# Normalisation, MLP and the normalisation behind it in one Block, with waits per chunk and shared PSUM banks

## The chip, the cores and the metric

One core of a Trainium2 chip. Its engines each run an instruction stream of their own and meet at semaphores: TensorE (PE, whose weight loads are listed apart as PEld), VectorE (DVE), ScalarE (ACT), GpSimd (POOL) and SyncE (SP). The metric is the device time of one execution in microseconds. Before the change it is 1927.45 us, the median of three runs (1926.4 to 1927.45).

## The reference, cut to what matters

The model is a chain: a two-block Swin transformer over 56 x 56 tokens of 64 channels, twelve layers of a small text recurrence, a Mamba block with its own MLP, and a mixture of experts. The change lies around the three MLPs. In the two Swin blocks, with t the token matrix:

```python
x = shortcut + h.reshape(B, H * W, C)
y = _layernorm(x, p['n2g'], p['n2b'])
y = jax.nn.gelu(y @ p['w1'].T + p['b1'], approximate=False)
return x + y @ p['w2'].T + p['b2']        # next block begins with _layernorm(x, n1g, n1b)
```

and behind the Mamba scan:

```python
y = _layer_norm(x + ssm, ln1_g, ln1_b)
ffn = gelu(gelu(y @ fc1_w.T + fc1_b) @ fc2_w.T + fc2_b)
return _layer_norm(y + ffn, ln2_g, ln2_b)
# then h = h + that, and _layernorm(h) goes into the experts
```

Each MLP widens 64 channels to 256 and comes back to 64. The third has a GELU outside the second product as well.

## The kernel before, in words

All tokens stand in SBUF as two tensors x and y of 128 partitions: two halves of 64 channels, 6336 columns, cut into 16 chunks of 396 (`CH`, `NCH`). A stage is a function that opens a Block: every engine enters it behind a barrier, runs the stream written for it, and leaves. So no instruction of a stage runs before the last one of the stage ahead, on whichever engine that is. Inside a Block the order on each engine is the written order, and semaphores that count up over the whole program tie the engines.

`crossed_norms` (lines 104 to 257) normalises chunk by chunk. An item is one chunk of one norm. PE centres it (line 178, into `xc`, a ring of six PSUM banks), ACT or DVE with POOL squares it (lines 231, 212 and 240), PE sums the squares (line 183, into `var`, two banks), ACT takes Ln and Exp (lines 227 and 222), DVE multiplies (line 198) and POOL applies gain and bias into the target (line 250). PE runs three items ahead with centring (`LAG`), ACT and DVE follow some items behind. With two norms at once the items alternate, the second norm five chunks behind the first; it reads what the first has added to x (lines 207 and 246).

`mlp` (lines 260 to 341) also goes by chunks. PE makes the two halves of the hidden layer (`first`, line 280, into `up`, four banks) and sums them into the output (`second`, line 292, into `down`, two banks), in the order first(c, 0), second(c-1, 0), first(c, 1), second(c-1, 1). ACT applies GELU (line 319) two at a time, and DVE adds the residual (line 338). With the outer GELU, ACT applies it (line 310) and DVE adds (line 334).

ACT holds one table of functions at a time: each norm loads the one with Ln and Exp at its start (line 216), each MLP the one with GELU (line 305).

Per Swin block the calls are attention, a norm, the MLP, and in the first block the norm of the next one. Behind Mamba come a norm, the third MLP, a Block with a single copy of a table `rank_all` on DVE (line 1927), and two norms at once. Between these stages there are six Block boundaries that the change touches: norm to MLP three times, MLP to norm once, and MLP to copy to norms.

Of the kernel before, what the change touches and what calls it, by code (L numbers as in the profile page):

```python
# [17 lines left out]
P = 128  # L18
# [6 lines left out]
CH = 396  # L25
# [77 lines left out]

def crossed_norms(core, *norms):

# [4 lines left out]
    nc = core.nc  # L110
    U = 4
    UX, UV, LAG = 6, 2, 3
    AHEAD = 5
    k = core.count_pass("crossed")
# [12 lines left out]
    def on_scalar(i):  # L127
        return i % 3 == 0
# [14 lines left out]
    with ExitStack() as ctx:  # L143
        xs = core.sb(ctx, f"cn{k}_xs", [P, U, CH])
        sq = core.sb(ctx, f"cn{k}_sq", [P, U, CH])
        lg = core.sb(ctx, f"cn{k}_lg", [P, U, CH])
        rs = core.sb(ctx, f"cn{k}_rs", [P, U, CH])
        sc = core.sb(ctx, f"cn{k}_sc", [P, U, CH])
        out = core.sb(ctx, f"cn{k}_out", [P, U, CH])
        xc = core.ps(ctx, f"cn{k}_xc", [P, UX, 512])  # L150
        var = core.ps(ctx, f"cn{k}_var", [P, UV, 512])

        def cols(t, c):
            return t[:, c * CH:(c + 1) * CH]

        with nc.Block() as block:
            @block.tensor
            def _(pe):
                for i in range(N + LAG):
                    v = i - LAG  # L160
                    if i < N:
                        norm, c = items[i]
                        pe.wait_ge(scaled, CREDIT + B + i + 1 - UX)
                        if norm is not norms[0]:
                            first = items.index((norms[0], c))
                            if norms[0].plus is not None:
                                pe.wait_ge(added, CREDIT + added_by[first])
                            else:
                                pe.wait_ge(normed, CREDIT + normed_by[first])
                    if v >= 0:  # L170
                        if on_scalar(v):
                            pe.wait_ge(scalar_squared, CREDIT + scalar_squares[v])
                        else:
                            pe.wait_ge(pool_squared, CREDIT + pool_squares[v])
                        pe.wait_ge(logged, CREDIT + B + v + 1 - UV)
                    for half in range(2):
                        if i < N:
                            m = pe.matmul(xc[halves[1 - half], i % UX, :CH], core.centre[halves[half], :],  # L178
                                          norm.src[halves[half], c * CH:(c + 1) * CH], start=True, stop=True)
                            if half:  # L180
                                m.then_inc(centre_mm, 1)
                        if v >= 0:
                            m = pe.matmul(var[halves[half], v % UV, :CH], core.ones64[halves[half], halves[half]],  # L183
                                          sq[halves[half], v % U, :], start=True, stop=True)
                            if half:
                                m.then_inc(var_mm, 1)

            @block.vector
            def _(dve):
                for i in range(N + 6):  # L190
                    v = i - 5
                    if 0 <= v < N:
                        norm, c = items[v]
                        dve.wait_ge(rstd, CREDIT + B + v + 1)
                        if norm.affine:
                            if v >= U and items[v - U][0].affine:
                                dve.wait_ge(normed, CREDIT + normed_by[v - U])
                            dve.tensor_tensor(sc[:, v % U, :], xc[:, v % UX, :CH], rs[:, v % U, :], ALU.mult).then_inc(scaled, 1)  # L198
                        else:
                            dve.tensor_tensor(cols(norm.dst, c), xc[:, v % UX, :CH], rs[:, v % U, :],  # L200
                                              ALU.mult).then_inc(scaled, 1)
                    v = i - 6
                    if 0 <= v < N and items[v][0].plus is not None:
                        norm, c = items[v]
                        dve.wait_ge(scaled, CREDIT + B + v + 1)
                        dve.wait_ge(added, CREDIT + added_by[v] - U)
                        dve.tensor_scalar(out[:, (added_by[v] - 1) % U, :], sc[:, v % U, :], norm.gamma, norm.beta, ALU.mult,
                                          ALU.add).then_inc(normed, 1)
                    if i < N and not on_scalar(i):
                        dve.wait_ge(centre_mm, CREDIT + B + i + 1)  # L210
                        dve.wait_ge(pool_squared, CREDIT + pool_squares[i] - (U - 1))
                        dve.tensor_copy(xs[:, (pool_squares[i] - 1) % U, :], xc[:, i % UX, :CH]).then_inc(copied, 1)  # L212
# [1896 lines left out]
```

## Time and profile before

| | us |
|---|---|
| median of three runs | 1927.45 |
| the profiled execution, its own time | 1928.96 |
| span of its trace | 1927.2 |
| busy PE / DVE / ACT / POOL | 1571.4 / 1369.3 / 1346.1 / 1274.2 |
| first norm ahead of an MLP and that MLP | in the stretch 305 to 392 |
| the second | in the stretch 670 to 748 |
| the third, with the two norms behind it | in the stretch 1525 to 1660 |

The trace gives start and length of each instruction. A line of the timeline merges instructions that follow each other closely (x12 is twelve of them), and the brackets tell how long the engine had been idle and who released it. The clock column is the TensorE clock granted, as a share of 2.4 GHz. A matmul of 396 columns in this data type shows as two instructions, so a PE group of the MLP (two matmuls) shows as x4. "PEq L156" as a releaser stands for the end of the Block ahead.

### The profile page before, as it was taken

The page shows a single profiled execution, that of the slowest core. Times are in us where ns is not written, and L with a number is a line of the kernel's source. Part 1 is how long each engine was busy: PE and PEld are TensorE (multiplying, and loading weights), DVE is VectorE, ACT ScalarE, POOL GpSimd, SP SyncE. Part 2 cuts the span into 40 slices and gives each one's busy share as a digit, 9 for nine tenths or more (in the row PEclk, how much of TensorE's full clock was granted, in tenths as well). Part 3 has the DMA queues.
Part 4 walks back from the last instruction along what each step waited for, and adds up shares of the span by engine and source line. Part 5 has one row for each costly group of instructions (what it writes and reads, how often), then busy time and mean ns, then how long its engine had stood idle before and what let it go on. Part 6 is the DMA issues. An engine that isn't in the chain of part 4 may idle for free. (4 is left out here: it accounts for less than half of the span.)

```text
span 1927.2 us, 44659 instructions
## 1 busy us (share of the span) xinstructions
PE 1571.4 (82%) x15704; PEld 625.1 (32%) x15704; DVE 1369.3 (71%) x1941; ACT 1346.1 (70%) x2676; POOL 1274.2 (66%) x1400
## 2 busy tenths in 40 slices
PE   7799997969999789767777777777766697799999
PEld 2355553326555423212222222222211122233332
DVE  5788895168888632889999999999999615612111
ACT  7688887668888675867766776766665477555555
POOL 5666574065676431699999999999998614444443
PEclk9799999989999998867767667776676699899999
DMA  2011100001010000566655556665555000122232
GB/s 80 13 23 21 21 16 2 1 5 26 19 21 19 7 1 1 120 142 140 134 122 120 122 129 133 136 133 126 120 120 119 23 1 0 35 61 67 67 70 46
DMA packets 94061, 123.30 MB, mean 64 GB/s; under 512 B 51040, under 2 KB 70816, under 8 KB 93600
## 3 DMA queue, kind: packets, MB, share of 16 engines
q1 hardware_dynamic: 93856, 120.58, 28.0%
q8 instruction: 127, 2.08, 0.5%
q14 instruction: 78, 0.64, 0.1%
HBM read 97.30 MB, written 17.23 MB: 59 GB/s over the span
## 5 line engine op out<-in xcount | busy, mean ns | idle before, releaser
L1507 POOL TENSOR_TENSOR mb_hc<-mb_hst,mb_crep 128x396 f32<-128x396 f32 x512 | 515.6, 1025 | 40.2 <-DVE mb_hst L1463 35.5
L1463 DVE TENSOR_TENSOR_SCAN mb_hst<-mb_da,mb_carry,mb_dr 128x396 f32<-128x396 f32 x448 | 514.4, 1149 | 0.0
L1327 ACT ACTIVATE mb_da<-mb_rep,a_t 128x396 f32<-128x396 f32 x512 | 304.8, 619 | 154.3 <-DVE mb_hst L1463 147.0
L1449 DVE TENSOR_TENSOR mb_dr<-mb_rep,mb_brep 128x396 f32<-128x396 f32 x512 | 336.5, 657 | 5.5 <-issue 5.5
L1277 PE MATMUL mb_ysum<-mb_hc,pack_mamba 128*32 128x396 f32 x1024 | 160.4, 710 | 108.9 <-POOL mb_hc L1507 108.3
L508 POOL TENSOR_TENSOR at_km<-at_kf,pack_base 128x784 f32<-128x784 f32 x128 | 195.7, 1534 | 69.7 <-ACT at_kf L744 69.7
L1710 ACT ACTIVATE me_hid<-me_ps,pack_moe 128x396 f32<-128x396 f32 x256 | 137.0, 587 | 122.1 <-PE me_ps L1644 122.1
L1698 POOL TENSOR_TENSOR me_xm<-y,me_spread 128x396 f32<-128x396 f32 x128 | 119.8, 937 | 137.5 <-PE me_ps L1644 122.5
L1265 PE MATMUL mb_brep<-mb_bc,pack_mamba 32*128 32x396 f32 x256 | 157.5, 704 | 31.3 <-DVE mb_dr L1449 30.6
L240 POOL TENSOR_TENSOR cn_sq<-cn_xs 128x396 f32<-128x396 f32 x82 | 69.4, 849 | 162.8 <-DVE cn_xs L212 162.2
L772 ACT ACTIVATE at_pt<-at_tp 98x512 f32<-98x512 f32 x256 | 137.6, 589 | 16.5 <-PE at_tp L620 15.9
L608 PE MATMUL at_scores<-at_km,at_qf 64*64 64x392 f32 x1024 | 117.6, 530 | 6.6 <-POOL at_km L508 5.0
L183 PE MATMUL cn_var<-cn_sq,pack_base 64*64 64x396 f32 x512 | 119.3, 552 | 2.8 <-ACT cn_lg L227 1.4
L1644 PE MATMUL me_ps<-me_xm,pack_moe 64*128 64x396 f32 x512 | 120.6, 548 | 0.2 <-POOL me_xm L1698 0.2
L1657 PE MATMUL me_ps<-me_hid,pack_moe 128*64 128x396 f32 x512 | 113.7, 524 | 0.0
L766 ACT ACTIVATE at_e<-at_e 128x784 f32<-128x784 f32 x128 | 110.1, 860 | 0.0
L620 PE MATMUL at_tp<-pack_base,at_e 64*98 64x64 f32 x2048 | 84.9, 223 | 20.6 <-ACT at_e L766 18.2
L178 PE MATMUL cn_xc<-x,pack_base 64*64 64x396 f32 x320 | 74.4, 552 | 33.3 <-DVE cn_sc L198 12.0
L1265 PEld LDWEIGHTS mb_brep<-mb_bc,pack_mamba 32*128 32x128 f32 x256 | 48.6, 235 | 149.0 <-issue 140.1
L1277 PEld LDWEIGHTS mb_ysum<-mb_hc,pack_mamba 128*32 128x32 f32 x1024 | 23.2, 125 | 223.0 <-POOL mb_hc L1507 215.4
L319 ACT ACTIVATE mlp_hid<-mlp_up,pack_swin 128x396 f32<-128x396 f32 x128 | 68.6, 586 | 38.5 <-PE mlp_down L292 37.2
L227 ACT ACTIVATE cn_lg<-cn_var,eps 128x396 f32<-128x396 f32 x128 | 74.4, 582 | 26.4 <-PE cn_var L183 25.8
(216 smaller groups left out, 3206.6 us busy)
## 6 DMA issues: line engine op xcount, KB each, us to landing
mb_rep<-dt_rows SPq DMA_DIRECT2D x128, 396.0 KB, 6.8
mb_crep<-c_rows SPq DMA_DIRECT2D x128, 198.0 KB, 8.6
dt_rows<-mb_dtu SPq DMA_DIRECT2D x32, 396.0 KB, 2.4
me_spread<-pick_rows SPq DMA_DIRECT2D x30, 396.0 KB, 5.2
at_xw<-at_xw SPq DMA_DIRECT2D x60, 98.0 KB, 2.6
out_dram<-me_tok SPq DMA_DIRECT2D x32, 99.0 KB
tx_w<-txt_w_dram SPq DMA_DIRECT2D x12, 129.0 KB, 2.4
pack_swin<-swin_dram SPq DMA_DIRECT2D x2, 649.5 KB, 5.6
```

The costliest lines, as they stand in the source:

```text
L183: m = pe.matmul(var[halves[half], v % UV, :CH], core.ones64[halves[half], halves[half]], sq[halves[half], v % U, :], start=True, stop=True)
L508: pool.tensor_tensor(km[:, j, 2 * q:2 * q + 2, :].rearrange("p w (h m) -> p w h m", m=WN), kf[:, j, 2 * q * WN:(2 * q + 2) * WN].rearrange ...
L772: act.activation(pt[:, q % 2, 0:8 * P].rearrange("p (w t n) -> p w t n", w=2, t=2)[:, :, part, :], tp[0:2 * WN, part, :].rearrange("p (w n ...
L1265: pe.matmul(brep[g4 % 2][:, :CH], p["sel_b"][:, nq, :], bc[:, k % BCB, :], start=True, stop=True).then_inc(b_mm, 1)
L1277: m = pe.matmul(ysum[32 * q:32 * q + 32, :CH], p["fold"], hc[:, (4 * g4 + q) % HCB, :], start=False, stop=(g4 % 4 == 3))
L1327: act.activation(da[:, g % DAB, :], rep[:, k % 2, w % 4, 0, :], ACT.Exp, scale=p["A"][:, w:w + 1]).then_inc(decay, 1)
L1449: dve.tensor_tensor(dr[g % DRB][:, :CH], rep[:, k % 2, w % 4, 1, :], brep[g4 % 2][:, :CH], ALU.mult).then_inc(driven, 1)
L1463: dve.tensor_tensor_scan(hst[:, g % HSB, :], da[:, g % DAB, :], dr[g % DRB][:, :CH], before, ALU.mult, ALU.add).then_inc(scanned, 1)
L1507: pool.tensor_tensor(hc[:, g % HCB, :], hst[:, g % HSB, :], crep[:, k % 2, w // 4, :], ALU.mult).then_inc(hc_done, 1)
L1644: m = pe.matmul(ps[UP[ex % 2][half]][:, :CH], p["w1"][halves[half], ex, :], xm[halves[half], g % XB, :], start=True, stop=True)
L1698: pool.tensor_tensor(xm[:, g % XB, :], xn[:, c * CH:(c + 1) * CH], spread[:, c % 2, ex, :], ALU.mult).then_inc(masked, 1)
L1710: act.activation(hid[:, ex % 4, half, :], ps[UP[ex % 2][half]][:, :CH], ACT.Gelu, bias=p["b1"][:, ex:ex + 1]).then_inc(gelued, 1)
```

## The change

The engine streams of a stage are no longer put into a Block by the stage itself. `norm_programs` and `mlp_programs` return the four streams, and `run` concatenates the streams of several stages, engine by engine, in one Block. `norms_around_mlp` does that for the norm, the MLP and, where there are any, the norms behind it.

The barrier's part is taken by waits per chunk: an up product waits until its chunk has been normed (`normed_by(c)`), and a centring of the norm behind waits until the MLP has written its chunk (`written_by(c)`). The MLP has no PSUM banks of its own now. It uses the six `xc` banks of the norm ahead: up in those of items 10 to 13 (banks 4, 5, 0, 1), down in those of items 14 and 15 (banks 2, 3), each from when DVE has multiplied that item (`scaled`). The norm behind takes them back in the order 0 to 5; items 2 and 3 therefore wait for chunks 14 and 15 to be written.

The table loads stay in the streams, now with no Block start ahead of them. The copy of `rank_all` moves from DVE, in a Block of its own, to POOL, which has nothing else to do in the third MLP. The arithmetic is unchanged, and so are the pieces of the loops.

```diff
+class NormTiles:
+    U, UX, UV = 4, 6, 2
...
+        self.xc = core.ps(ctx, f"cn{k}_xc", [P, self.UX, 512])
+        self.var = core.ps(ctx, f"cn{k}_var", [P, self.UV, 512])
...
+def run(nc, *stages):
+    with nc.Block() as block:
+        @block.tensor
+        def _(pe):
+            for stage in stages:
+                stage.tensor(pe)
...
+def norms_around_mlp(core, norm, mlp_args, norms_after=(), while_mlp=None):
+    with ExitStack() as ctx:
+        tiles = NormTiles(core, ctx)
+        first, normed_by = norm_programs(core, tiles, (norm,))
+        middle, written_by = mlp_programs(core, ctx, tiles, normed_by, *mlp_args)
+        if while_mlp is not None:
+            middle.gpsimd = while_mlp
+        stages = [first, middle]
+        if norms_after:
+            stages.append(norm_programs(core, tiles, norms_after, written_by)[0])
+        run(core.nc, *stages)
...
                 pe.wait_ge(scaled, CREDIT + B + i + 1 - UX)
+                if written_by is not None and norm is norms[0]:
+                    signal, count = written_by(max(c, NCH - 4 + i) if 2 <= i < 4 else c)
+                    pe.wait_ge(signal, count)
...
-        up = core.ps(ctx, f"mlp{k}_up", [P, 4, 512])
-        down = core.ps(ctx, f"mlp{k}_down", [P, 2, 512])
+    def up(n):
+        return tiles.xc[:, (NCH - 6 + n) % 6, :]
+    def down(n):
+        return tiles.xc[:, (NCH - 2 + n) % 6, :]
...
             pe.wait_ge(gelued, CREDIT + 4 * B + 4 * (c - 1) + 2 * h + 2)
+            if c == 0:
+                pe.wait_ge(scaled, all_scaled - 4 + 2 * h)
+            signal, count = normed_by(c)
+            pe.wait_ge(signal, count)
...
             if h == 0:
+                if c < 2:
+                    pe.wait_ge(scaled, all_scaled - 1 + c)
...
-                crossed_norms(core, Norm(x, y, sw["g2"], sw["n2"]))
-                mlp(core, y, sw["w1"], sw["b1"], sw["w2"], sw["b2"], x, x, False, True)
+                norms_around_mlp(core, Norm(x, y, sw["g2"], sw["n2"]),
+                                 (y, sw["w1"], sw["b1"], sw["w2"], sw["b2"], x, x, False, True), into_swin[i + 1:])
...
+            def copy_ranks(pool):
+                pool.wait_ge(moe_in, 16)
+                pool.tensor_copy(rank_all[:, :], moe["rank"]).then_inc(made, 1)
+            norms_around_mlp(core, Norm(y, y, p["ln1_g"], p["ln1_b"]),
+                             (y, p["fc1"], p["b_fc1"], p["fc2"], p["b_fc2"], y, y, True, False),
+                             (Norm(y, y, p["ln2_g"], p["ln2_b"], plus=x), Norm(x, y)), copy_ranks)
```

TensorE, end of the first norm ahead of an MLP and start of that MLP, before (cn1 is the norm, mlp0 the MLP, in brackets the semaphores waited for):

```order
L183 MATMUL cn1_var<-cn1_sq,pack_base 64x396 [waits cn_logged,cn_scalar_squared]
L183 MATMUL cn1_var<-cn1_sq,pack_base 64x396
L156 UNCONDITIONAL_BRANCH
L273 UNCONDITIONAL_BRANCH [waits barrier_Pool_Activation_PE_DVE_SP_release]
L280 MATMUL mlp0_up<-y,pack_swin0 128x396 [waits mlp_gelu]
L280 MATMUL mlp0_up<-y,pack_swin0 128x396
L280 MATMUL mlp0_up<-y,pack_swin0 128x396 [waits mlp_gelu]
L280 MATMUL mlp0_up<-y,pack_swin0 128x396
L280 MATMUL mlp0_up<-y,pack_swin0 128x396 [waits mlp_gelu]
L280 MATMUL mlp0_up<-y,pack_swin0 128x396
L292 MATMUL mlp0_down<-mlp0_hid,pack_swin0 64x396 [waits mlp_written,mlp_gelu]
L292 MATMUL mlp0_down<-mlp0_hid,pack_swin0 64x396
```

The same place now (line 344 is the up product, line 358 the down product, and both write into the norm's `xc`):

```order
L238 MATMUL cn1_var<-cn1_sq,pack_base 64x396 [waits cn_logged,cn_scalar_squared]
L238 MATMUL cn1_var<-cn1_sq,pack_base 64x396
L344 MATMUL cn1_xc<-y,pack_swin0 128x396 [waits cn_normed,cn_scaled,mlp_gelu]
L344 MATMUL cn1_xc<-y,pack_swin0 128x396
L344 MATMUL cn1_xc<-y,pack_swin0 128x396 [waits cn_normed,cn_scaled,mlp_gelu]
L344 MATMUL cn1_xc<-y,pack_swin0 128x396
L344 MATMUL cn1_xc<-y,pack_swin0 128x396 [waits cn_normed,mlp_gelu]
L344 MATMUL cn1_xc<-y,pack_swin0 128x396
L358 MATMUL cn1_xc<-mlp0_hid,pack_swin0 64x396 [waits mlp_written,cn_scaled,mlp_gelu]
L358 MATMUL cn1_xc<-mlp0_hid,pack_swin0 64x396
```

The two branches with the barrier are gone, and each up product waits for one semaphore more (cn_normed).

ScalarE at the same place, before:

```order
L227 ACTIVATE cn1_lg<-cn1_var,eps 128x396 [waits cn_rstd,cn_var]
L222 ACTIVATE cn1_rs<-cn1_lg 128x396 [waits cn_scaled,cn_logged]
L156 UNCONDITIONAL_BRANCH
L303 UNCONDITIONAL_BRANCH [waits barrier_Pool_Activation_PE_DVE_SP_release]
L305 ACT_TABLE_LOAD
L319 ACTIVATE mlp0_hid<-mlp0_up,pack_swin0 128x396 [waits mlp_down,mlp_up]
L319 ACTIVATE mlp0_hid<-mlp0_up,pack_swin0 128x396
```

And now:

```order
L280 ACTIVATE cn1_lg<-cn1_var,eps 128x396 [waits cn_rstd,cn_var]
L275 ACTIVATE cn1_rs<-cn1_lg 128x396 [waits cn_scaled,cn_logged]
L370 ACT_TABLE_LOAD
L384 ACTIVATE mlp0_hid<-cn1_xc,pack_swin0 128x396 [waits mlp_down,mlp_up]
L384 ACTIVATE mlp0_hid<-cn1_xc,pack_swin0 128x396
```

The table load stands directly behind the last Exp.

TensorE, end of the first MLP and start of the norm behind it, before:

```order
L292 MATMUL mlp0_down<-mlp0_hid,pack_swin0 64x396 [waits mlp_gelu]
L292 MATMUL mlp0_down<-mlp0_hid,pack_swin0 64x396
L272 UNCONDITIONAL_BRANCH
L157 UNCONDITIONAL_BRANCH [waits barrier_Pool_Activation_PE_DVE_SP_release]
L178 MATMUL cn2_xc<-x,pack_base 64x396 [waits cn_scaled]
L178 MATMUL cn2_xc<-x,pack_base 64x396
L178 MATMUL cn2_xc<-x,pack_base 64x396 [waits cn_scaled]
```

And now:

```order
L358 MATMUL cn1_xc<-mlp0_hid,pack_swin0 64x396 [waits mlp_gelu]
L358 MATMUL cn1_xc<-mlp0_hid,pack_swin0 64x396
L233 MATMUL cn1_xc<-x,pack_base 64x396 [waits mlp_written,cn_scaled]
L233 MATMUL cn1_xc<-x,pack_base 64x396
L233 MATMUL cn1_xc<-x,pack_base 64x396 [waits mlp_written,cn_scaled]
L233 MATMUL cn1_xc<-x,pack_base 64x396
L233 MATMUL cn1_xc<-x,pack_base 64x396 [waits mlp_written,cn_scaled]
```

The centring of the first chunks stands directly behind the last down product.

## Rows read from the trace of the kernel before

**Rows 1.** Busy time by stretch: us, then each engine, granted clock, DMA share, GB/s.

```profile
337.00:392.00 55.00, 54.08 (x254) 16.04 (x250) 9.65 (x16) 34.40 (x65) 0.00 (x0) 0.98 0.00 1
```

**Rows 2.** Timeline, first norm to MLP: start, length, engine, line, operation, idle before.

```profile
331.65 0.88 PE L183 MATMUL cn_var<-cn_sq,pack_base 64*64 64x396 f32 x4 [0.34 <-ACT cn_lg L227]
...
332.10 0.57 DVE L198 TENSOR_TENSOR cn_sc<-cn_xc,cn_rs 128x396 f32<-128x396 f32 x1 [0.48 <-ACT cn_rs L222]
...
333.62 0.53 ACT L222 ACTIVATE cn_rs<-cn_lg 128x396 f32<-128x396 f32 x1
...
334.86 0.67 POOL L250 TENSOR_SCALAR y<-cn_sc,pack_swin 128x396 f32<-128x396 f32 x1 [0.37 <-DVE cn_sc L198]
...
335.84 1.28 ACT L305 ACT_TABLE_LOAD   x1 [1.69 <-PEq L156]
...
335.88 4.06 PE L280 MATMUL mlp_up<-y,pack_swin 64*128 64x396 f32 x12 [3.35 <-PEq L156]
...
337.50 1.07 ACT L319 ACTIVATE mlp_hid<-mlp_up,pack_swin 128x396 f32<-128x396 f32 x2 [0.38 <-PE mlp_up L280]
...
339.87 0.89 PE L292 MATMUL mlp_down<-mlp_hid,pack_swin 128*64 128x396 f32 x4
```

**Rows 3.** Timeline, steady MLP, TensorE; then the separate semaphore instructions of line 290.

```profile
379.37 0.94 PE L280 MATMUL mlp_up<-y,pack_swin 64*128 64x396 f32 x4
...
380.23 0.89 PE L292 MATMUL mlp_down<-mlp_hid,pack_swin 128*64 128x396 f32 x4
...
381.05 0.94 PE L280 MATMUL mlp_up<-y,pack_swin 64*128 64x396 f32 x4
...
381.92 0.89 PE L292 MATMUL mlp_down<-mlp_hid,pack_swin 128*64 128x396 f32 x4
...
L290 PEldq EVENT_SEMAPHORE  x32: 51/51/51, 338.6 to 742.5; - x32
```

**Rows 4.** Timeline, first MLP to the norm behind it.

```profile
389.64 1.07 ACT L319 ACTIVATE mlp_hid<-mlp_up,pack_swin 128x396 f32<-128x396 f32 x2 [0.61 <-PE mlp_down L292]
...
390.76 0.89 PE L292 MATMUL mlp_down<-mlp_hid,pack_swin 128*64 128x396 f32 x4 [0.57 <-ACT mlp_hid L319]
...
391.80 0.63 DVE L338 SCALAR_TENSOR_TENSOR x<-mlp_down,pack_swin,x 128x396 f32 x1 [1.49 <-PE mlp_down L292]
...
392.71 1.28 ACT L216 ACT_TABLE_LOAD   x1 [2.01 <-PEq L272]
...
392.75 2.21 PE L178 MATMUL cn_xc<-x,pack_base 64*64 64x396 f32 x12 [1.11 <-PEq L272]
```

**Rows 5.** Groups by line, ScalarE's table loads: busy, mean ns, idle before and releaser.

```profile
L305 ACT ACT_TABLE_LOAD x3 | 3.8, 1283 | 5.1 <-PEq L156 5.1
...
L1349 ACT ACT_TABLE_LOAD x16 | 20.5, 1283 | 0.3
```

**Rows 6.** Timeline, third norm to MLP.

```profile
1546.20 0.53 ACT L222 ACTIVATE cn_rs<-cn_lg 128x396 f32<-128x396 f32 x1
...
1550.19 1.07 ACT L319 ACTIVATE mlp_hid<-mlp_up,pack_mamba 128x396 f32<-128x396 f32 x2 [0.48 <-PE mlp_up L280]
...
1552.93 1.59 PE L292 MATMUL mlp_down<-mlp_hid,pack_mamba 128*64 128x396 f32 x4
```

**Rows 7.** Timeline, third MLP to the two norms behind it.

```profile
1606.65 0.89 PE L292 MATMUL mlp_down<-mlp_hid,pack_mamba 128*64 128x396 f32 x4 [1.07 <-ACT mlp_hid L319]
...
1607.59 0.59 ACT L310 ACTIVATE mlp_out<-mlp_down,pack_mamba 128x396 f32<-128x396 f32 x1 [0.99 <-PE mlp_down L292]
...
1608.33 0.57 DVE L334 TENSOR_TENSOR y<-y,mlp_out 128x396 f32 x1 [1.98 <-ACT mlp_out L310]
...
1609.77 3.25 PE L178 MATMUL cn_xc<-y,pack_base 64*64 64x396 f32 x9 [2.24 <-PEq L1923]
...
1614.13 0.59 ACT L227 ACTIVATE cn_lg<-cn_var,eps 128x396 f32<-128x396 f32 x1 [2.24 <-PE cn_var L183]
```

**Rows 8.** Busy time of a short stretch, columns as in rows 1.

```profile
335.80:337.20 1.40, 1.32 (x5) 0.83 (x7) 0.00 (x0) 1.28 (x1) 0.00 (x0) 0.58 0.00 0
```

More of the change, by code:

```diff
@@ new lines, in gpsimd @@
+    def gpsimd(pool):
+        for i in range(N + 5):
+            if i < N and not on_scalar(i):
+                xs_c = xs[:, (pool_squares[i] - 1) % U, :]
+                pool.wait_ge(copied, CREDIT + pool_squares[i])
+                pool.wait_ge(var_mm, CREDIT + B + i + 1 - U)
+                pool.tensor_tensor(sq[:, i % U, :], xs_c, xs_c, ALU.mult).then_inc(pool_squared, 1)
+            v = i - 5
+            if v >= 0 and items[v][0].affine:
+                norm, c = items[v]
+                if norm.plus is not None:
+                    pool.wait_ge(normed, CREDIT + normed_by[v])
+                    pool.tensor_tensor(cols(norm.plus, c), cols(norm.plus, c), out[:, (added_by[v] - 1) % U, :],
+                                       ALU.add).then_inc(added, 1)
+                else:
+                    pool.wait_ge(scaled, CREDIT + B + v + 1)
+                    pool.tensor_scalar(cols(norm.dst, c), sc[:, v % U, :], norm.gamma, norm.beta, ALU.mult,
+                                       ALU.add).then_inc(normed, 1)
@@ new lines, in scalar, with close, body @@
+    def scalar(act):
+        act.preload_act_table(ACT.Gelu)
+        def close(c, j):
+            act.wait_ge(down_mm, CREDIT + 2 * B + 2 * c + 2)
+            act.wait_ge(written, CREDIT + B + c + 1 - 2)
+            act.activation(out[:, j, :], down(j)[:, :CH], ACT.Gelu, bias=b2).then_inc(closed, 1)
+        def body(i):
+            for j in range(2):
+                c = i * 2 + j
+                for h in range(2):
+                    act.wait_ge(up_mm, CREDIT + 2 * B + 2 * c + h + 1)
+                    act.wait_ge(down_mm, CREDIT + 2 * B + 2 * (c - 1) + h + 1)
+                    for half in range(2):
+                        act.activation(hid[:, 2 * h + half, :], up(2 * h + half)[:, :CH], ACT.Gelu,
+                                       bias=b1[:, h:h + 1]).then_inc(gelued, 1)
+                    if h == 0 and outer_gelu and not (isinstance(c, int) and c == 0):
+                        close(c - 1, 1 - j)
+        peeled(act, NCH // 2, body)
+        if outer_gelu:
+            close(NCH - 1, 1)
```

344 lines of the change are left out of this document (153 added, 191 removed).

## The prediction

> **What bounds the kernel now.** I read the page first. No engine is busy over 82% of the span, and the stages stand one behind the other, so what an edit gives is read at the boundary that it touches. Then the stretches of the MLP: in the first one TensorE is busy 54.08 of 55.00 us and ScalarE 34.40 [rows 1]. So the MLP itself is bound by TensorE, and a group of two matmuls (x4 in the rows) follows the last one by 0.86 or 0.82 us [rows 3]. The change does not shorten that. Last the timeline around the boundaries, engine by engine. At the end of a norm TensorE finishes its last sums at 331.65 + 0.88 = 332.53. ScalarE's last Exp ends at 333.62 + 0.53 = 334.15, and GpSimd's last write at 334.86 + 0.67 = 335.53, which is what the barrier waits for. Only then ScalarE loads its GELU table (335.84) and TensorE starts (335.88) [rows 2]. At the end of the MLP it is the other way round: TensorE and ScalarE are done at 391.65 and 390.71, and VectorE's last add ends at 392.43 [rows 4]. Each boundary is a drain and a refill, and the work of the next stage that needs only early chunks stands behind the last chunk.
>
> **Norm to MLP, three times.** In the new order ScalarE's table load follows its last Exp with no wait: 334.15 to 335.45, a load being 1.28 us. TensorE has put up(0,0) and up(0,1) into the gap behind 332.53 (two groups at about 0.7 us, so to 333.9; the banks of items 10 to 13 are free by then, since VectorE has multiplied item 13 at 332.10 + 0.57 = 332.67). So the first GELU starts at 335.45, not at 337.50: 2.05 us earlier, of which 1.69 is the wait ahead of the load and 0.38 the wait for the first product [rows 2]. The three boundaries are alike: the three loads of line 305 stood idle 5.1 us together [rows 5]. For the third I get 1546.20 + 0.53 + 1.30 = 1548.03 against 1550.19, so 2.15 us [rows 6].
>
> What follows is TensorE's, and there the clock decides. Before, the granted clock was 0.58 just behind the boundary (the lower of the two levels, 1.2 GHz, for most of it), after 3.35 us of idle TensorE [rows 2, 8]. Behind an idle of 2.24 us nine instructions took 3.25 us, 0.36 each [rows 7], and behind an idle of 1.11 us twelve took 2.21 us, 0.18 each [rows 4]: the lower level there, the higher one here. In the new order TensorE idles from about 333.9 until the first two GELUs are done, 335.45 + 1.07 = 336.5, so 2.6 us. That lies above the case that fell and below 3.35, but a run of matmuls now stands just ahead of the gap. If the clock falls, the next two groups (up(1,0), down(0,0)) take 1.5 to 1.6 us each, as the slow group of [rows 6] did (1.59 where the same form takes 0.89 at the high level), so 1.4 us more. Before, the group ahead of the first down product took 339.87 - 338.57 = 1.30 where 0.87 is the steady pace, so 0.4 of that was paid there already. So a Swin boundary gives 2.05 - 1.4 + 0.4 = 1.05 us with a fall and 2.05 + 0.4 = 2.45 without. I take 1.6, just below the middle since both longer idles fell. If the fall reaches a third group, 0.4 is left. At the third boundary the kernel before was slow through its first down product [rows 6], so there is nothing more to lose: 2.15 with a fall, 2.15 + 1.4 = 3.55 without, and I take 2.5.
>
> **MLP to norm.** At the first MLP TensorE can centre chunk 0 directly behind its last down product, 391.65 against 392.75: 1.1 us. ScalarE's load ends at 390.71 + 1.30 = 392.01 against 392.71 + 1.28 = 393.99, and its first Square then waits for the product of chunk 0 (391.65 + 4 x 0.18 = 392.4), so 1.6 us. The wait of item 3 for chunk 15 is over at 392.43, when TensorE still centres chunks 1 and 2. The first sums need both engines, and TensorE has three items to centre ahead of them, so I take 1.2 of 1.1 to 1.6 [rows 4].
>
> At the third MLP the gap is wider, since the copy of the ranks has its Block too: TensorE ends at 1607.54 and starts at 1609.77, at the low level [rows 7]. New: chunks 0 to 2 at 0.18 an instruction from 1607.54 to about 1609.7; the last add is done at 1608.90, so item 3 does not wait for it; ScalarE's load ends at 1607.59 + 0.59 + 1.30 = 1609.48, Square ends half a microsecond later, and eight instructions at 0.18 bring the first Ln to about 1611.5. It stood at 1614.13: 2.6 us. If the clock falls here too, 0.7 of it is lost; if VectorE's and GpSimd's squares set the pace, it is 0.6 more. Range 1.9 to 3.2 [rows 7]. The copy itself costs nothing: GpSimd has no other work in the MLP (0.00 us in rows 1), and nobody waits for it before the experts.
>
> **Waits that are added.** Each up product waits for one semaphore more (cn_normed), 96 in the three MLPs. It is long raised for all but the first items. What such a wait costs shows in the down products: those of one half wait for one semaphore, those of the other for two, and the second is an instruction of its own, 51 ns, 16 per MLP. Yet the two kinds of down group follow their up group after 0.86 and 0.87 us [rows 3]. The sequencer works ahead under the matmuls that still run. I take zero. The bounds are a gain of nothing and 96 x 0.051 = 4.9 us. The waits on mlp_written in the norm stand where TensorE is not the last; zero as well, and what they cost without that cover is 32 x 0.051 = 1.6 us. The shared banks add no wait inside the loop, as up still has four and down two. Behind them queued on TensorE is all of the MLP, which is why the first ones matter: they need items 11 and 13 multiplied, and 13 is at 332.67 [rows 2], before up(0,1) can start.
>
> **The sum.** 1.6 + 1.6 + 2.5 + 1.2 + 2.6 = 9.5 us. The bounds of the terms add to 0.4 + 0.4 + 2.15 + 1.1 + 1.9 = 6.0 and 2.45 + 2.45 + 3.55 + 1.6 + 3.2 = 13.3. The profiled execution took 1928.96 us (span 1927.2 and 1.76 around it), so it would take 1919.5. The median of the runs lies 1.5 us under that execution, so I predict 1918.0.
>
> **Rivals.**
> (a) The added waits are not hidden on up products: 4.9 us come back, gain 4.6, 1922.9. For it: the up products have no second wait now, so no row shows one there. Against it: the down rows above. 8%.
> (b) The load does not move up. ScalarE stood idle 1.69 and 2.01 us ahead of its loads [rows 2, 4], and if part of that were the engine emptying itself and not the barrier, it would stay behind the last Exp. With all of 1.69 kept, the norm-to-MLP boundaries give 0.4 each; at the two others the load ends 1.69 later than worked out above, which leaves 0.3 and 0.9: 2.4 us in all. With half of it kept it is 9.5 - 5 x 0.85 = 5.3. I put it between, at a gain of 3.5 and 1924.0. Against it: line 1349's sixteen loads stand inside a stream behind activations, with 0.3 us of idle for all of them together [rows 5]. 5%. The Trainium skill (ScalarE: Activation LUTs, What ACT_TABLE_LOAD costs) states this case: a load of about 1283 ns and a drain of about 1380 ns with every switch. The trace has its 1283 and shows no drain between those activations and the load; by the rule's 1.38 at each boundary the sum would be an estimated 4 us.
> (c) Slower: the second wait keeps an up group's weight load from being made under the matmuls ahead. A group takes 0.86 us of which the matmuls are 4 x 0.18 = 0.72 [rows 3, 4]; the other 0.14 is what already stands open when the form changes. Once more as much for each up group is 13.4 us for 96, and less the gain of 9.5 the kernel takes 1931.4. It decides from 9.5 / 96 = 0.10 us per up group on. Against it again the down rows, whose pace does not see their second wait. 4%.
> (d) The change does not do what it says: something keeps the engines together at the boundary, such as a bank that is not free. The order shows no barrier left, and each bank is free at the times above. Gain about 0 to 2, 1926.5. 3%.
>
> **How the numbers follow.** Forecast 80%, (a) 8, (b) 5, (c) 4, (d) 3. 0.2% is 3.9 us, about what a measurement of this kernel can tell from no change; so faster means under 1923.6. The forecast's whole range lies there (1914.2 to 1921.5), most of (a) and some of (b): 88%. Within 0.2%: the rest of (a) and (b), and (d): 8%. Slower: 4%. The range for 8 in 10 takes in the forecast's bounds and (a): 1913.5 to 1923.0.
>
> **What would show it.** In the profile after: the GELU load within 0.1 us behind the last Exp, with no idle ahead of it in the groups; the first two up groups ahead of that load on TensorE; the clock in the 3 us behind the first GELUs, near 0.5 or near 1; a steady up-to-down pace of still 0.86 and 0.82 us, where (a) would show 0.87 to 0.91 after each down group and (c) 0.95 or more; the first centring within 0.1 us of the last down product; the first Ln of the last pair of norms 2.6 us nearer to the last outer GELU. The prediction is wrong if the pace inside the MLP moves, or if the stages between (attention, scan, experts) change their length by over 1 us.

## The result and the profile after

The changed kernel takes 1919.27 us (median of 7 runs, 1916.92 to 1924.07). The kernel before took 1929.24 us in the same timing (7 runs, 1926.4 to 1935.21). The ratio is 0.9949 with a 95% interval of 0.9936 to 0.9963, so 9.8 us faster, 7.1 to 12.3. The prediction was 9.5 us and 1918.0. The time lies 1.3 us above the forecast although the gain does not lie below it, because the kernel before stood at 1929.24 here and at 1927.45 when the forecast was made. The profiled execution took 1918.13 us, its span is 1916.3 us.

The timeline of the first boundary from norm to MLP, after the change (the columns as in rows 2; the up product is line 344 now, the down product line 358, and both write into cn_xc):

```profile
332.95 1.60 PE L344 MATMUL cn_xc<-y,pack_swin 64*128 64x396 f32 x8
...
334.11 0.53 ACT L275 ACTIVATE cn_rs<-cn_lg 128x396 f32<-128x396 f32 x1
...
334.66 1.28 ACT L370 ACT_TABLE_LOAD   x1
...
335.96 2.03 ACT L384 ACTIVATE mlp_hid<-cn_xc,pack_swin 128x396 f32<-128x396 f32 x4
...
337.08 1.69 PE L344 MATMUL cn_xc<-y,pack_swin 64*128 64x396 f32 x4 [2.53 <-ACT mlp_hid L384]
...
338.71 1.59 PE L358 MATMUL cn_xc<-mlp_hid,pack_swin 128*64 128x396 f32 x4
...
341.09 0.89 PE L358 MATMUL cn_xc<-mlp_hid,pack_swin 128*64 128x396 f32 x4
```

Two up groups stand behind the norm's last sums on TensorE, at 332.95, ahead of the table load. The load starts at 334.66, 0.02 us behind the last Exp, where it had waited 1.69 us [rows 2]. The GELUs of two groups follow in one row (x4). Then TensorE had idled 2.53 us, and the next two groups take 1.6 us each. The group of ScalarE's loads shows that the wait is gone at all three MLPs (0.1 us of idle together, 5.1 in rows 5):

```profile
L370 ACT ACT_TABLE_LOAD x3 | 3.8, 1283 | 0.1
```

The clock behind that gap, at the first MLP and at the third (columns as in rows 1, the granted clock third from the end):

```profile
337.00:340.00 3.00, 2.92 (x8) 0.80 (x8) 0.00 (x0) 0.99 (x3) 0.00 (x0) 0.50 0.00 0
...
1546.60:1550.00 3.40, 3.38 (x18) 1.02 (x18) 0.00 (x0) 2.00 (x4) 0.00 (x0) 1.00 0.02 5
```

At the first it fell to 0.50, the lower level of 1.2 GHz, for 3 us. At the third it stayed at 1.00. Inside the MLP the pace has not moved, 0.87 and 0.81 us from group to group, as in rows 3:

```profile
385.63 0.94 PE L344 MATMUL cn_xc<-y,pack_swin 64*128 64x396 f32 x4
...
386.50 0.89 PE L358 MATMUL cn_xc<-mlp_hid,pack_swin 128*64 128x396 f32 x4
...
387.31 0.94 PE L344 MATMUL cn_xc<-y,pack_swin 64*128 64x396 f32 x4
```

The boundary from the first MLP to the norm behind it:

```profile
389.17 1.07 ACT L384 ACTIVATE mlp_hid<-cn_xc,pack_swin 128x396 f32<-128x396 f32 x2 [0.61 <-PE cn_xc L358]
...
390.26 1.28 ACT L269 ACT_TABLE_LOAD   x1
...
391.11 1.88 PE L233 MATMUL cn_xc<-x,pack_base 64*64 64x396 f32 x10
...
392.04 0.50 ACT L284 ACTIVATE cn_sq<-cn_xc 128x396 f32<-128x396 f32 x1 [0.50 <-PE cn_xc L233]
```

The load follows the last GELU at once. The first centring stands at 391.11, directly behind the last down product, and the first Square waits 0.50 us for it. Last the third MLP, its start and its end:

```profile
1543.65 0.53 ACT L275 ACTIVATE cn_rs<-cn_lg 128x396 f32<-128x396 f32 x1
...
1545.49 2.03 ACT L384 ACTIVATE mlp_hid<-cn_xc,pack_mamba 128x396 f32<-128x396 f32 x4
...
1546.62 0.94 PE L344 MATMUL cn_xc<-y,pack_mamba 64*128 64x396 f32 x4 [2.53 <-ACT mlp_hid L384]
...
1547.48 0.89 PE L358 MATMUL cn_xc<-mlp_hid,pack_mamba 128*64 128x396 f32 x4
...
1601.29 2.21 PE L233 MATMUL cn_xc<-y,pack_base 64*64 64x396 f32 x12
...
1601.41 0.59 ACT L375 ACTIVATE mlp_out<-cn_xc,pack_mamba 128x396 f32<-128x396 f32 x1 [0.99 <-PE cn_xc L358]
...
1602.01 1.28 ACT L269 ACT_TABLE_LOAD   x1
...
1605.04 0.59 ACT L280 ACTIVATE cn_lg<-cn_var,eps 128x396 f32<-128x396 f32 x1 [1.23 <-PE cn_var L238]
```

The first groups behind the third MLP's GELUs run at the high level (0.94 and 0.89 us where they take 1.69 and 1.59 at the first MLP). So do the first centrings at its end: twelve instructions in 2.21 us, where nine had taken 3.25 [rows 7]. The first Ln comes 3.63 us behind the start of the last outer GELU; it was 6.54.

The span is now cut at instructions on ScalarE that both kernels have, worked out from the timelines. E is the start of the last Exp of a norm. G is the start of the last row of GELUs of a Swin MLP (the last two), or of the last outer GELU of the third. Each column is one execution:

| stretch | before | after | gain |
|---|---|---|---|
| start to the last activation of the first attention | 309.45 | 309.94 | -0.49 |
| from there to E of the first norm ahead of an MLP | 24.17 | 24.17 | 0.00 |
| **E to G, first MLP** | 56.02 | 55.06 | 0.96 |
| **G to E, first MLP to norm** | 23.60 | 22.50 | 1.10 |
| second attention | 250.72 | 251.44 | -0.72 |
| to E of the second norm ahead of an MLP | 24.91 | 25.88 | -0.97 |
| **E to G, second MLP** | 55.93 | 55.10 | 0.83 |
| Mamba | 776.60 | 774.83 | 1.77 |
| to E of the third norm ahead of an MLP | 24.80 | 24.73 | 0.07 |
| **E to G, third MLP** | 61.39 | 57.76 | 3.63 |
| **G to E, third MLP to the two norms** | 51.41 | 48.55 | 2.86 |
| experts, to the end | 268.20 | 266.34 | 1.86 |

The five stretches that the change touches give 9.4 us. The others give 1.5 us with no edit in them. Together that is the 10.9 us between the two spans. The 9.8 us of the timing are nearer to the 9.4.

### The profile page after: what moved, and what is told of

It is laid out like the page before. It is cut to its first block and busy times, and to the rows that moved or that the text cites. A ratio compares the mean times of both kernels' runs of the same rounds, so it can differ in the third digit from the quotient of the medians.

```text
span 1916.3 us, 44721 instructions
## 1 busy us (share of the span) xinstructions
PE 1572.9 (82%) x15704; PEld 624.1 (33%) x15704; DVE 1368.9 (71%) x1940; ACT 1345.5 (70%) x2676; POOL 1274.5 (67%) x1401
## 5 line engine op out<-in xcount | busy, mean ns | idle before, releaser
L1532 DVE TENSOR_TENSOR_SCAN mb_hst<-mb_da,mb_carry,mb_dr 128x396 f32<-128x396 f32 x448 | 455.9, 1018 | 0.0
L1518 DVE TENSOR_TENSOR mb_dr<-mb_rep,mb_brep 128x396 f32<-128x396 f32 x512 | 278.3, 544 | 6.7 <-issue 6.7
L384 ACT ACTIVATE mlp_hid<-cn_xc,pack_swin 128x396 f32<-128x396 f32 x128 | 68.3, 587 | 40.3 <-PE cn_xc L358 40.3
```

Source lines behind the costliest of these rows:

```text
L1518: dve.tensor_tensor(dr[g % DRB][:, :CH], rep[:, k % 2, w % 4, 1, :], brep[g4 % 2][:, :CH], ALU.mult).then_inc(driven, 1)
L1532: dve.tensor_tensor_scan(hst[:, g % HSB, :], da[:, g % DAB, :], dr[g % DRB][:, :CH], before, ALU.mult, ALU.add).then_inc(scanned, 1)
```

## The experiments

Each run was timed side by side with the kernel before, on the same chip. The first four share one timing, the next four another, the last three a third. The gain is what the ratio takes off the median of before in that timing.

| run | what it is | ratio (95%) | gain, us |
|---|---|---|---|
| e1_front | norm and MLP joined, norms behind apart | 0.9952 (0.9935 to 0.9969) | 9.3 (6.0 to 12.6) |
| e2_back | MLP and norms behind joined, norm ahead apart | 0.9972 (0.996 to 0.9985) | 5.4 (2.9 to 7.7) |
| e3_ranks | before, without the copy's Block | 0.9991 (0.9979 to 1.0003) | 1.7 (-0.6 to 4.1) |
| e4_waits | changed, 336 more waits | 0.9937 (0.9925 to 0.9949) | 12.2 (9.9 to 14.5) |
| e8_after | changed, unedited | 0.9955 (0.9941 to 0.9968) | 8.7 (6.2 to 11.4) |
| e5_fill | changed, six fillers in the gap | 0.9949 (0.9935 to 0.9962) | 9.8 (7.3 to 12.5) |
| e6_fill2 | e5 and six more in the last norms | 0.9947 (0.9934 to 0.9961) | 10.2 (7.5 to 12.7) |
| e7_all | changed, up products wait for the whole norm | 0.997 (0.9959 to 0.9981) | 5.8 (3.7 to 7.9) |
| e11_after | changed, unedited | 0.9938 (0.9924 to 0.9951) | 12.0 (9.5 to 14.7) |
| e9_fill3 | as e5, three fillers | 0.9922 (0.9908 to 0.9936) | 15.1 (12.4 to 17.8) |
| e10_fill33 | as e6, three and three | 0.9922 (0.9908 to 0.9937) | 15.1 (12.2 to 17.8) |

e8 and e11 are the changed kernel again:

> The changed kernel once more, unedited, on the chip of the next three and in their rounds, as the measure for them: 9.8 us faster than before by the first timing (interval 7.1 to 12.3), 9.4 by the boundaries in the profiles. All theories expect 9 to 10.5.

> The changed kernel, unedited, on the chip of the next two and in their rounds, as the measure for them. Two timings gave 9.8 and 8.7 us faster than before; all theories expect 8 to 10.5.

Measured 1919.66 and 1919.56 us; the gain of e11, 12.0, is above what was expected, and there it was the kernel before that was slower. The kernel before moved more from timing to timing (1929.24, 1932.32, 1928.75, 1931.56) than the changed one, so I also compare medians of the changed kernel and of its variants directly.

The stretches of the table above, in the profile of each run (again one execution each):

| stretch | before | after | e8 | e11 | e1 | e2 | e3 | e4 | e7 | e5 | e6 | e9 | e10 |
|---|---|---|---|---|---|---|---|---|---|---|---|---|---|
| E to G, first MLP | 56.02 | 55.06 | 55.05 | 53.59 | 55.19 | 56.25 | 56.02 | 53.60 | 55.82 | 54.78 | 54.77 | 53.59 | 53.60 |
| G to E behind it | 23.60 | 22.50 | 22.50 | 22.50 | 23.85 | 22.50 | 23.60 | 22.67 | 22.50 | 22.49 | 22.51 | 22.52 | 22.52 |
| E to G, second MLP | 55.93 | 55.10 | 55.07 | 55.19 | 55.19 | 56.15 | 55.89 | 55.05 | 55.78 | 54.78 | 54.77 | 53.59 | 53.60 |
| E to G, third MLP | 61.39 | 57.76 | 57.76 | 57.75 | 57.76 | 61.64 | 60.17 | 57.79 | 59.69 | 58.94 | 58.97 | 57.79 | 57.79 |
| G to E behind it | 51.41 | 48.55 | 48.58 | 48.56 | 51.25 | 48.64 | 47.68 | 48.64 | 46.43 | 47.70 | 48.55 | 48.70 | 48.55 |

**Only norm and MLP joined (e1).**

```diff
-        stages = [first, middle]
-        if norms_after:
-            stages.append(norm_programs(core, tiles, norms_after, written_by)[0])
-        run(core.nc, *stages)
+        run(core.nc, first, middle)
+        if norms_after:
+            run(core.nc, norm_programs(core, tiles, norms_after, written_by)[0])
```

> Norm and MLP share a Block, the norms behind them have their own; the rank copy stays on GpSimd in the MLP. Theory: the gain sits at the boundaries and adds up. From the two profiles the three norm-to-MLP boundaries gave 0.96, 0.83 and 3.63 us, 5.4 together, and the Block of the rank copy held 0.84 us between the last add and the next Block; so 5.9 to 6.3 us faster than before, with no idle ahead of the GELU loads and 2.0 us of idle ahead of the table load of the norm behind the first MLP. Rival 1: the boundaries only pay together, because the gain is TensorE's clock, which this kernel meets in another phase; then between 3 and 8 with no relation to 5.4. Rival 2: part of the 9.8 us came from the stages between (the profiles differ there by 1.5 us with no edit in them); then this kernel is under 4.5 us faster.

Measured: 9.3 us faster (6.0 to 12.6), more than expected, and rival 2 (under 4.5) is out. Its six runs fall into 1918 (two) and 1923 to 1926 us (four), and the profiled one was of the slower kind. The timing does not tell the theory from rival 1. The stretches do: the three MLPs stand at 55.19, 55.19 and 57.76, within 0.13 us of the changed kernel, so the boundaries from norm to MLP pay without the ones behind. The stretch behind the third MLP gained 0.16 us although the copy's Block is gone. The load's line there in the kernel before, then the timeline in e1:

```profile
1609.74 1.28 ACT L216 ACT_TABLE_LOAD   x1 [1.56 <-PEq L1923]
...
1607.33 1.28 ACT L268 ACT_TABLE_LOAD   x1 [1.01 <-PEq L126]
...
1607.52 3.52 PE L232 MATMUL cn_xc<-y,pack_base 64*64 64x396 f32 x9 [1.84 <-PEq L126]
```

Idle ahead of the load is 1.01 us where it was 1.56 us, but TensorE's first nine instructions take 3.52 us, at the low level. What the Block gave was mostly lost to the clock: the first Ln stands 6.42 us behind the last outer GELU's start, where it was 6.54.

**Only MLP and norms joined (e2).**

```diff
-        stages = [first, middle]
+        run(core.nc, first)
+        stages = [middle]
```

> The norm ahead of each MLP has a Block of its own again, MLP and norms behind share one. Theory: only the two MLP-to-norm boundaries pay, 1.10 and 2.86 us by the profiles (the latter with the rank copy's Block in it), 4.0 us faster than before; first Ln of the last pair of norms about 3.6 us behind the start of the last outer GELU where it was 6.5. Rival 1: the clock behind the third MLP falls without the earlier boundaries moved, then 2.5 to 3.2 us only. Rival 2: gain from the stages between, then over 5.5 us here too.

Measured: 5.4 us faster (2.9 to 7.7). The expected 4.0 lies inside, and so do both rivals, so the timing does not tell them apart. The stretches behind the MLPs are 22.50 and 48.64, those of the changed kernel, and the first Ln stands 3.63 us behind the last outer GELU's start as there, which speaks against rival 1. The three MLPs are back at 56.25, 56.15 and 61.64, within 0.25 us of before. With e1 this shows that the two kinds of boundary pay separately, each in its own stretch. The medians of that timing agree roughly: the joined kernel with more waits (e4, below, 1919.48) is 6.0 us under e2 and 4.8 under e1, where the stretches give 5.4 for the boundaries ahead of the MLPs and 4.0 for those behind.

**Only the copy's Block removed (e3, the edit against the kernel before).**

```diff
+                @block.gpsimd
+                def _(pool):
+                    while_mlp(pool)
...
-            with nc.Block() as block:
-                @block.vector
-                def _(dve):
-                    dve.wait_ge(moe_in, 16)
-                    dve.tensor_copy(rank_all[:, :], moe["rank"]).then_inc(made, 1)
```

> The kernel before, with all its barriers but the one of the rank copy, which moves to GpSimd in the third MLP. Theory: the Block goes from 1608.90 to 1609.74, of which one barrier of 0.3 us stays, so 0.5 us faster than before; and TensorE's idle there shrinks from 2.24 to about 1.7 us, so that the clock may hold and 1.3 us more be gained: 0.5 to 1.8. Rival: the Block was hidden (the table load can start no sooner), 0.0.

Measured: 1.7 us faster (-0.6 to 4.1), no difference that these runs can tell. Its profile is of the fastest of its twelve executions (1922.77 us; they reach to 1933.88), so it shows what can happen and not what usually does. It is the case that the expectation named:

```profile
1607.16 1.28 ACT L216 ACT_TABLE_LOAD   x1 [1.01 <-PEq L272]
...
1607.19 2.21 PE L178 MATMUL cn_xc<-y,pack_base 64*64 64x396 f32 x12 [1.69 <-PEq L272]
```

TensorE idled 1.69 us in place of 2.24, and the clock stayed up (twelve in 2.21 us). The first Ln came 4.59 us behind the last outer GELU's start in place of 6.54: 1.95 us, near the 1.8 of the expectation's upper end. The stretch took 47.68, 3.7 us under before; the rest fell later in the two norms, with no edit there. The edit at this place is the same as in e1, at an idle of 1.69 and 1.84 us, once with the high level and once with the low one. A barrier less has no fixed price here.

The same profile shows something about the kernel before. Up to the third MLP e3 is that kernel, and its third norm-to-MLP boundary went otherwise than in rows 6:

```profile
1547.63 4.07 PE L280 MATMUL mlp_up<-y,pack_mamba 64*128 64x396 f32 x12 [3.35 <-PEq L156]
...
1551.63 0.89 PE L292 MATMUL mlp_down<-mlp_hid,pack_mamba 128*64 128x396 f32 x4
```

The first down product took 0.89 us and not 1.59, behind the same idle of 3.35 us, and the stretch 60.17 and not 61.39 (e2, with the Block at this place too, has 61.64). So how long the low level lasts behind this boundary also differs between executions, and it is worth 1.2 us of the kernel before.

**More waits on up products (e4).**

```diff
             pe.wait_ge(signal, count)
+            if c >= 2:
+                for name in ("cn_logged", "cn_rstd", "cn_var", "cn_scaled"):
+                    pe.wait_ge(s(name), all_scaled)
```

> The changed kernel, and each up product from chunk 2 on (84 groups) waits for four more semaphores that have long been raised. Theory: such waits are worked off under the matmuls that still run, so within 1 us of the changed kernel (9 to 10 us faster than before) and the pace of up and down groups still 0.82 and 0.86 us. Rival (a) of the prediction: each wait costs 51 ns in the open, 336 of them 17 us, so 7 us slower than before and an up group 0.2 us later behind its down group. In between: the sequencer hides some two or three of them and 1 to 8 us come out.

Measured: 1919.48 us, inside the changed kernel's 1919.27 to 1919.66 (from other timings; the unedited kernel was not in this one). The 336 waits cost nothing that shows. The clock behind the gap of the first MLP in its profile, then the first groups there and three of the steady part:

```profile
338.00:340.00 2.00, 2.00 (x12) 0.50 (x9) 0.00 (x0) 1.05 (x3) 0.00 (x0) 1.00 0.00 0
...
337.70 0.94 PE L347 MATMUL cn_xc<-y,pack_swin 64*128 64x396 f32 x4 [2.54 <-ACT mlp_hid L387]
...
338.57 0.89 PE L361 MATMUL cn_xc<-mlp_hid,pack_swin 128*64 128x396 f32 x4
...
376.38 0.94 PE L347 MATMUL cn_xc<-y,pack_swin 64*128 64x396 f32 x4
...
377.25 0.89 PE L361 MATMUL cn_xc<-mlp_hid,pack_swin 128*64 128x396 f32 x4
...
378.06 0.94 PE L347 MATMUL cn_xc<-y,pack_swin 64*128 64x396 f32 x4
```

The pace is 0.87 and 0.81 us with five waits per up group beside the one for GELU. Rival (a) of the prediction is out, and so is (c): a weight load held back by waits would show here more than in the changed kernel. The profile shows one thing more that was not looked for. At the first MLP the clock did not fall, though TensorE had idled 2.54 us, as long as in the changed kernel, and the stretch is 53.60. It is not the waits that do this: e11 is the changed kernel unedited and has 53.59 there, against 55.06 and 55.05 in the two other profiles of it. Whether the clock falls in that gap differs between executions, and it is worth 1.46 us (55.06 - 53.60).

**Six fillers in the gap (e5), and six more (e6).**

```diff
+            if c == 1:
+                pe.wait_ge(s("cn_logged"), all_scaled - 1)
+                for _ in range(6):
+                    pe.matmul(tiles.var[:, 0, :CH], w1[halves[0], 0, :], src[halves[0], :CH], start=True, stop=True)
```

e6 has in addition, ahead of item 6 of the last two norms:

```diff
+                if written_by is not None and len(norms) == 2 and i == 6:
+                    for _ in range(6):
+                        pe.matmul(xc[halves[0], 0, :CH], core.centre[halves[1], :], norms[0].src[halves[1], :CH],
+                                  start=True, stop=True)
```

> The changed kernel with six matmuls whose product nobody reads (into a free var bank) ahead of the third up group of each MLP, in the gap in which TensorE waits for the first GELUs. Theory: at the two Swin boundaries the clock fell in that gap, and two groups took 1.62 and 1.52 us where 0.86 and 0.82 are the pace, so 1.45 us each; the six fill 2.0 of 2.5 us, the clock holds, and the kernel is 2.5 to 3 us faster than the changed one; in the trace up(1,0) and down(0,0) at 0.94 and 0.89 in all three MLPs. Rival: the clock falls anyway or the slow groups are off the path that sets the end, then 0; or the filler runs past the GELUs, up to 0.5 us lost at each.

> As the one with fillers in the MLP gaps, and six more ahead of the first item of the second of the last two norms, where TensorE idles 3.2 us and then runs at the low level for 3.2 us. Theory: the first item of that norm gets its sums some 0.7 us sooner, but from there ScalarE and VectorE set the pace, and the slow matmuls cost 1 to 1.5 us in all; so 1 to 1.5 us faster than with the first fillers alone. Rival: TensorE is not late behind that gap, since items wait for VectorE (the centring waits for cn_sc longest in that stretch); then 0.0 to 0.3.

Measured: 1920.27 and 1918.55 us, neither told apart from the changed kernel's 1919.66 in that timing. The theory missed for both. Line 366 is the filler:

```profile
336.33 3.82 PE L366 MATMUL cn_var<-y,pack_swin 64*128 64x396 f32 x11
...
339.99 0.49 PE L366 MATMUL cn_var<-y,pack_swin 64*128 64x396 f32 x1
...
337.90 2.03 ACT L388 ACTIVATE mlp_hid<-cn_xc,pack_swin 128x396 f32<-128x396 f32 x4
...
341.07 0.89 PE L358 MATMUL cn_xc<-mlp_hid,pack_swin 128*64 128x396 f32 x4
...
338.00:340.00 2.00, 2.00 (x9) 1.24 (x9) 0.00 (x0) 1.94 (x4) 0.00 (x0) 1.00 0.00 0
```

The clock held, 1.00. But the twelve filler instructions follow each other after 0.33 us ((3.82 - 0.49 for the last) / 10), where those of the two up groups do after 0.16 ((1.60 - 0.49) / 7). The fillers all use the same 64 rows of the array, and the up products alternate between the halves. That these run side by side is a reading that fits and was not tested; the fillers also all write one PSUM bank, which the up products do not, and no run separates the two. The last filler ended at 339.99 + 0.49 = 340.48, 1.5 us behind the GELUs that TensorE waits for (337.90 + 1.07 = 338.97). The down product started 5.02 us behind the last Exp's start where it is 3.84 when the clock holds without fillers (e4), so 1.2 us were lost to them. That is the third possibility of the expectation, the filler that runs past the GELUs, at more than the 0.5 us it gave. Against the changed kernel each Swin MLP gained 0.3 us, since there the clock had fallen, and the third, where it had not, lost 1.2. In e6 the second fillers ran past their gap too: the Ln behind them waited 3.51 us for its sums, 2.93 in the changed kernel, and the last stretch stayed at 48.55.

**Three fillers (e9), and three more (e10).** The same edits with `range(3)`.

> The fillers of the MLP gap cut from six matmuls to three. With six the granted clock stayed at 1.00, but twelve instructions took 3.9 us (0.33 each, since they all use the same 64 rows of the array and do not run side by side as the up products of two halves do), 2 us past the GELUs. Theory: three take 2.0 us and end ahead of them, the clock holds, and both Swin MLPs come down from 55.1 us (last Exp to last GELU) to 53.6, the value of the run with more waits, in whose profile the clock did not fall; the third stays at 57.8; 2.5 to 3 us faster than the changed kernel. Rival: half the array in use is not enough to hold the clock over this shorter stretch, then 55.1 and no gain. Second rival: the clock holds here and falls somewhere else instead, so that the boundaries gain 3 us and the whole less than 1.

> As the one before, and three fillers in TensorE's idle of 3.2 us in the last two norms. Theory: the 20 instructions behind it run at the high level; that stretch of norms (last outer GELU to last Exp) comes down from 48.6 to about 47.5, and the kernel is 1 us faster than with the first fillers alone. Rival: VectorE and ScalarE set the pace there and 48.4 or more comes out.

Measured: e9 takes 1915.83 us (1913.4 to 1917.77), e11_after in the same timing 1919.56 (1917.23 to 1921.49). The ratios to before are 0.9922 and 0.9938, so 3.7 us by the medians and 3.1 by the ratios, where 2.5 to 3 were expected. The intervals of the two ratios overlap a little; all three medians of the changed kernel lie 3.4 us or more above, and e10, with the same fillers in the MLPs, repeats the time. In the timeline and in the window behind it:

```profile
334.43 2.15 PE L366 MATMUL cn_var<-y,pack_swin 64*128 64x396 f32 x6
...
336.01 2.04 ACT L388 ACTIVATE mlp_hid<-cn_xc,pack_swin 128x396 f32<-128x396 f32 x4
...
337.13 0.94 PE L344 MATMUL cn_xc<-y,pack_swin 64*128 64x396 f32 x4 [0.55 <-ACT mlp_hid L388]
...
337.00:340.00 3.00, 2.87 (x14) 1.00 (x16) 0.00 (x0) 2.05 (x5) 0.00 (x0) 1.00 0.01 3
```

The fillers end at 336.58, ahead of the GELUs; TensorE idles 0.55 us in place of 2.53, the clock is 1.00, and the group is 0.94. Both Swin MLPs are at 53.59 or 53.60, in e9 and in e10: four of four. In the five profiles of joined kernels without fillers (after, e8, e11, e4, e1) eight of the ten are at 55.05 to 55.19 and two at 53.6. The third MLP, whose clock held anyway, stays at 57.79. Since the whole kernel gained what the two boundaries did (2 x 1.5 us), the second rival, a fall elsewhere in exchange, is out. This is the version that beats both kernels, 15.1 us faster than before (12.4 to 17.8).

The second fillers gained nothing: e10 takes 1915.75 us, and its stretch behind the third MLP is 48.55, where it is 48.70 in e9 and 48.55 in the changed kernel. Line 221 is the filler:

```profile
1604.03 2.21 PE L221 MATMUL cn_xc<-y,pack_base 64*64 64x396 f32 x6 [0.43 <-DVE cn_sc L256]
...
1606.75 0.84 PE L237 MATMUL cn_xc<-x,pack_base 64*64 64x396 f32 x1 [0.52 <-POOL x L302]
...
1606.00:1610.00 4.00, 3.48 (x21) 1.27 (x24) 1.28 (x3) 1.64 (x4) 1.72 (x2) 0.61 0.00 0
```

They followed each other after 0.34 us in the gap and TensorE idled only 0.52 us behind them, yet the clock fell (0.61 over the 4 us). Why it held behind the same fillers in the MLP and not here stays open. The expectation's other case, that VectorE and ScalarE set the pace there, is not tested by it.

**One wait for the whole norm (e7).**

```diff
-            signal, count = normed_by(c)
+            signal, count = normed_by(NCH - 1)
```

> The changed kernel with every up product waiting for the last chunk of the norm instead of its own: the Block is joined, the waits per chunk are not used. Theory: TensorE then starts up(0,0) when GpSimd has written chunk 15, 336.0 in place of 332.95, at or after the end of the GELU load (335.94), and after 3.0 us of idle, so at the low level: first GELU 1.5 us later than in the changed kernel, and 0.4 to 1.5 lost per MLP, 3 us in all (6.5 us faster than before). Rival: only the barrier itself cost, and the early products are worth nothing; then as fast as the changed kernel.

Measured: 5.8 us faster than before (3.7 to 7.9), 1922.91 against 1919.66, so 3.3 us lost to the waits for all; 3 were expected. The intervals of the two ratios overlap, but six of the seven executions lie above all five of the changed kernel (at most 1920.32), and the stretches below speak the same way, so the rival is out. In the profile:

```profile
333.89 1.28 ACT L370 ACT_TABLE_LOAD   x1
...
335.40 3.79 PE L344 MATMUL cn_xc<-y,pack_swin 64*128 64x396 f32 x12 [3.15 <-POOL y L302]
...
336.37 2.28 ACT L384 ACTIVATE mlp_hid<-cn_xc,pack_swin 128x396 f32<-128x396 f32 x4 [1.19 <-PE cn_xc L344]
```

The load still follows the last Exp at 333.87, but TensorE starts at 335.40, after 3.15 us of idle, and the first GELU waits 1.19 us for its product. The MLPs are at 55.82, 55.78 and 59.69: 0.8, 0.7 and 1.9 us worse than the changed kernel, 3.4 together. Against before its MLPs gain 0.20, 0.15 and 1.70, so of the 5.4 us of the norm-to-MLP boundaries the joined Block alone gives 2.0 and the waits per chunk 3.4. With the third boundary of before as e3 shows it (60.17), the joined Block gives 0.8. The profiled execution is the fastest of the seven, 1917.44 us, although its MLPs are slower: its last two norms took 46.43 in place of 48.55, with the clock at 1.00 throughout.

## Why the prediction was right

**Norm to MLP, ScalarE's side.** Right to 0.1 us at the first and the third. From the last Exp's start to the first GELU it was 337.50 - 333.62 = 3.88 us and is 335.96 - 334.11 = 1.85, so 2.03; predicted 2.05. At the third it was 3.99 and is 1.84, so 2.15 as predicted.

**Norm to MLP, TensorE's clock.** The two cases were priced about right, and the choice between them was not made. With a fall I had 1.05 us for a Swin MLP, measured 0.96 and 0.83; without one 2.45, and e4 and e11 show 2.42 and 2.43. I took 1.6, a value that occurs in neither, and this term was mis-sized by 0.6 and 0.8 us. At the third MLP I had 2.15 and 3.55 and took 2.5; it did not fall, and 3.63 came out, 1.1 more. Of that 3.63, 1.2 us are due to the execution of before that both the forecast and the measurement start from: "nothing more to lose" held there, but against the same boundary in e3 the gain is 60.17 - 57.76 = 2.4. The misses have opposite signs and cancel (0.6 + 0.8 against 1.1). That the sum holds to 0.3 us is in this part luck.

**MLP to norm.** 1.2 predicted, 1.10 measured; 2.6 predicted, 2.86 measured in the stretch and 6.54 - 3.63 = 2.91 at the first Ln. TensorE began the norms behind the third MLP at the high level, as assumed.

**Added waits.** Zero predicted, and nothing that shows even with 336 more beside the 96 (e4).

**Rivals.** (a) and (c) fell with e4. (b), a table load that keeps its idle time, fell with the profile: 0.1 us for three loads. The drain that the Trainium skill (ScalarE: Activation LUTs, What ACT_TABLE_LOAD costs) states for a switch of tables does not show here: the load starts 0.02 us behind the Exp's end, and the first GELU 0.02 us behind the load's. (d), a gain of 0 to 2 us, fell with the time.

**The check that failed.** I had written that the prediction is wrong if a stage between changes its length by over 1 us. Mamba and the experts did, by 1.8 and 1.9, and the norm behind the second attention by -1.0. In e3, which is the kernel before up to the third MLP, Mamba took 774.16 us, 2.4 less than before's 776.60, with no edit ahead of it. In the three profiles of the unedited changed kernel the first row of the table, up to the end of the first attention, took 309.94, 310.31 and 312.84 us. So these stretches move by 2 to 3 us without a cause in the code, and a limit of 1 us was too narrow for them. They are no part of the change's gain as far as the runs show.

## What to carry to other kernels

Where stages that go chunk by chunk follow each other, a barrier costs the drain and the refill, and what it is worth is read as the time from the last instruction that the bounding engine really needs to its next start, engine by engine. Behind it stands TensorE's clock: a gap of 2.5 us cost 1.5 us more in the groups that followed in eight of ten cases at the Swin MLPs and nothing in two, and a few matmuls that nobody reads in that gap made that none of four. They must end before the work that they fill for is ready. One profile on each side does not tell such a chance from the effect of an edit. Price such a two-valued term as two cases and name the likelier; a value between them is one that no run shows.

## What the runs showed of the hardware that was not expected

Matmuls of 64 rows that all use the same half of the array (and write one bank) followed each other after 0.33 us per instruction of 396 columns, at a granted clock of 1.00 (e5). In groups that alternate between the halves it is 0.16 us (eight in 1.60 us). Counting a filler's length from the pace of alternating groups made it twice too long.

The clock fell behind idles of TensorE of 2.53 (changed kernel, first MLP), 1.84 (e1) and 0.52 us (e10, behind fillers), and did not fall behind 2.54 (e4, first MLP), 2.53 (changed kernel, third MLP) and 1.69 us (e3). The length of the gap alone does not tell; what does was not found out.
